# One tile of every 32 picked out of an on-chip copy of the node table, in the last two gather passes

### Which function is being tuned?

```python
h = relu(layernorm(x)); x = x + L0(h)      # 8 relations mixed from 4 bases, edges weighted
h = relu(layernorm(x)); x = x + L1(h)      # one weighted mean over incoming edges
h = relu(layernorm(x)); x = x + L2(h)      # two relational layers, 10 relations each:
def _rgcn_layer(x, src, dst, edge_type, w_rel, root, bias):
    seg = dst * NUM_REL + edge_type
    xs = x[src]
    sums = segment_sum(xs, seg, num_segments=N * NUM_REL)
    cnt = segment_sum(ones(seg.shape), seg, num_segments=N * NUM_REL)
    mean = (sums / maximum(cnt, 1.0)[:, None]).reshape(N, NUM_REL, -1)
    return einsum('nrd,rdo->no', mean, w_rel) + x @ root + bias
h = relu(layernorm(x)); x = x + L3(h)      # mean of incoming rows, two products, row norm
```

### Which lines change?

In bodies 1 to 22 of passes 2 and 3, one tile of the 32 (slot 9 of the second half of the body, turn 12) is no longer gathered: 22 gathers of each pass are left out. In its place the rows are selected on chip. ScalarE copies the table of the pass once, at its start, into free places of the chip's memory (in pass 2 into hb, in pass 3 into three pieces). For a selected tile VectorE spreads its 128 source indices over 128 columns, TensorE turns them, and VectorE copies them back, so that every partition holds the row of indices. Then, for each of the 25 blocks of the table, VectorE compares that row with the block's node numbers (a 128x128 one-hot in f32) and TensorE adds one-hot times block into one bank. The 25 are spread over the turns 12 to 15 of one body and 0 to 6 of the next, two or three in each; a ring of four one-hots lies between the engines. ScalarE copies the bank to where the group's product reads it (turn 8). The products of a block wait for that copy, since both use bank 7. The last one begun in a pass is not used. In pass 2 body 0 is taken out of the loop.

```diff
+MADE_AT = 4
+MADE_RING = 4
+MADE_FROM, MADE_END = 12, 6
...
+        hi_col = sb("hi_col", [P, NB])
+        src_wide = weight[:, 0:P]
+        src_rows = weight[:, P:2 * P]
+        made_oh = weight[:, 2 * P:(2 + MADE_RING) * P].rearrange("p (s e) -> p s e", s=MADE_RING)
+        made_msg = type10[:, 4 * P:5 * P]
+        src_bank, made_bank = bank[4][:, 3 * P:4 * P], bank[7][:, 3 * P:4 * P]
+        made_slot = MADE_AT * GT + GT - 1
...
+        early_part = agg[:, R2 * RW:col_small].bitcast(F32)
+        def table_block(k, i):
+            if k == 2:
+                return hb[:, i, :]
+            place = i
+            for part in (early_part, local, type10):
+                n = part.shape[1] // F
+                if place < n:
+                    return part[:, place * F:(place + 1) * F]
+                place -= n
...
                         for j in range(GT):
                             s = u * GT + j
+                            if made and s == made_slot:
+                                continue
                             gather(pool, msg[:, s, :],
                                    stage[:, u // PAIR, s % (PAIR * GT):s % (PAIR * GT) + 1],
                                    tables[1 if k == 3 else 0]).then_inc(gathered[s], 16)
+                if k == 0:
+                    with pool.Fori(0, ITER) as i:
+                        ring_turns(i, False)
+                else:
+                    with pool.Fori(0, 4) as i:
+                        ring_turns(i, False)
+                    with pool.Fori(0, NB - 3) as j:
+                        ring_turns(2 * j + 4, False)
+                        ring_turns(2 * j + 5, True)
+                    ring_turns(ITER - 1, False)
         def pool_general(pool):
             for n, (k, _, relations, before) in enumerate(ROUNDS):
...
+        def made_turns(b, u):
+            first, last = (isinstance(b, int) and b == e for e in (0, NB - 2))
+            return MADE_FROM - 4 <= u <= BODY and not last, u <= MADE_END and not first
+        def made_blocks(begins, ends, u):
+            t, turns = (u - MADE_FROM) % BODY, MADE_END + BODY - MADE_FROM + 1
+            return range(t * NB // turns, (t + 1) * NB // turns) if begins and u >= MADE_FROM or ends else []
...
+        def act_copy_table(act, k):
+            act.wait_ge(h_done, k * NB + 1)
+            if k == 2:
+                act.activation(hb[:, 0:NFULL, :], h2[:, 0:NFULL, :], ACT.Copy).then_inc(table_copied, 1)
+            else:
+                i = 0
+                for part in (early_part, local, type10):
+                    n = min(part.shape[1] // F, NFULL - i)
+                    act.activation(part[:, 0:n * F].rearrange("p (b f) -> p b f", f=F), h2[:, i:i + n, :],
+                                   ACT.Copy).then_inc(table_copied, 1)
+                    i += n
+            act.activation(table_block(k, NFULL)[0:NREST, :], h2[0:NREST, NFULL, :],
+                           ACT.Copy).then_inc(table_copied, 1)
+        def act_made(act, k, b):
+            act.wait_ge(made_mm, NB * b + NB * (GATHER[k] - 1) * (NB - 2))
+            act.sem_inc(act_go, 1)
+            act.activation(made_msg, made_bank, ACT.Copy).then_inc(made_ready, 1)
...
                 for u in range(RING):
                     if b is not None:
                         act_finish(act, k, b, first_turn + u)
+                        if k and first_turn + u == MADE_END + 2 and not (isinstance(b, int) and b == 0):
+                            act_made(act, k, b)
                     act_build(act, k, g + u + LAG, u + LAG)
                     if u == 0 and flushes is not None:
...
                         act_root4(act, j - 1)
                     if u >= 2 and u % 2 == 0:
                         act_row(act, j, u // 2 - 1)
+                    if u == MADE_END + 2 and not (isinstance(j, int) and j == 0):
+                        act_made(act, k, j)
                     stage_turn(BODY * j + HEAD, u)
             for u in range(HEAD):
...
-        def pe_group(pe, k, g, u, ring_no, parity, carry):
+        def pe_made(pe, k, b, u):
+            q0 = (GATHER[k] - 1) * (NB - 2)
+            begins, ends = made_turns(b, u)
+            if begins and u == MADE_FROM - 3:
+                pe.wait_ge(src_wide_ready, b + (q0 + 1))
+                if k == 3:
+                    pe.wait_ge(root4_added, b + (0 if isinstance(b, int) and b == 0 else 1))
+                pe.matmul(src_bank, src_wide, ident[:, :], start=True, stop=True).then_inc(src_turned, 1)
+            if begins and u == MADE_FROM:
+                pe.wait_ge(table_copied, 2 if k == 2 else 6)
+                pe.wait_ge(comb_done, b + (k * NB + 2))
+                if not (isinstance(b, int) and b == 0):
+                    pe.wait_ge(made_ready, b + (GATHER[k] - 1) * (NB - 3))
+            for i in made_blocks(begins, ends, u):
+                m, n = rows(i), NB * q0 + (i + 1 if begins else i + 1 - NB)
+                pe.wait_ge(made_oh_ready, NB * b + n)
+                pe.matmul(made_bank, made_oh[0:m, i % MADE_RING, :], table_block(k, i)[0:m, :],
+                          start=(i == 0), stop=(i == NB - 1)).then_inc(made_mm, 1)
+        def pe_group(pe, k, g, u, ring_no, parity, carry, made=None, place=None):
...
-                pe.wait_ge(gathered[s], ring_no * 16 + 16 * (gi * ITER + 1))
+                rows_of = msg[:, s, :]
+                if s == made_slot and made is not None:
+                    pe.wait_ge(made_ready, made + (gi - 1) * (NB - 3))
+                    rows_of = made_msg
+                elif s == made_slot:
+                    skipped = max(gi - 1, 0) * (NB - 3)
+                    pe.wait_ge(gathered[s], (ring_no if place is None else place) * 16 + 16 * (gi * ITER + 1 - skipped))
+                else:
+                    pe.wait_ge(gathered[s], ring_no * 16 + 16 * (gi * ITER + 1))
-                last = pe.matmul(ps[:, 0:n], msg[:, s, :], hot, start=(j == 0), stop=(j == GT - 1))
+                last = pe.matmul(ps[:, 0:n], rows_of, hot, start=(j == 0), stop=(j == GT - 1))
...
+            if not (isinstance(b, int) and b == 0):
+                pe.wait_ge(src_copied, ((b if not isinstance(b, int) else min(b, NB - 2)) +
+                                        (GATHER[k] - 1) * (NB - 2)))
...
+            if k >= 2 and not (isinstance(b, int) and b == 0):
+                pe.wait_ge(made_ready, ((b if not isinstance(b, int) else min(b, NB - 3)) +
+                                        (GATHER[k] - 1) * (NB - 3)))
...
+                    if k and b is not None:
+                        pe_made(pe, k, b, first_turn + u)
...
+        def dve_made(dve, k, b, u):
+            q0 = (GATHER[k] - 1) * (NB - 2)
+            begins, ends = made_turns(b, u + 1)
+            if begins and u == MADE_FROM - 4:
+                t = GT * BODY * b + (GT * (BODY + HEAD + RING) + made_slot)
+                dve.tensor_copy(src_wide, src[:, bass.ds(t, 1)].broadcast_to([P, P])).then_inc(src_wide_ready, 1)
+            if begins and u == MADE_FROM - 2:
+                dve.wait_ge(src_turned, b + (q0 + 1))
+                dve.sem_inc(dve_go, 1)
+                dve.tensor_copy(src_rows, src_bank).then_inc(src_copied, 1)
+                dve.wait_ge(src_copied, b + (q0 + 1))
+            for i in made_blocks(begins, ends, u + 1):
+                m, n = rows(i), NB * q0 + (0 if begins else -NB) + (i + 1 - MADE_RING if i >= MADE_RING else 0)
+                if not (isinstance(b, int) and NB * b + n == 0):
+                    dve.wait_ge(made_mm, NB * b + n)
+                    dve.sem_inc(dve_go, 1)
+                dve.tensor_scalar(made_oh[0:m, i % MADE_RING, :], src_rows[0:m, :], hi_col[0:m, i:i + 1], None,
+                                  ALU.is_equal).then_inc(made_oh_ready, 1)
...
                         finish(b, u)
                     dve_build(dve, k, g + u + LAG, u % RING + LAG)
                     dve_add(dve, k, g + u, u % RING, places[u])
+                    if k and b is not None:
+                        dve_made(dve, k, b, u)
                     if k == 3 and b is not None and not (isinstance(b, int) and b == 0):
                         if u == 7:
                             dve_root4(dve, b - 1)
```

More of the change, by code:

```diff
@@ L313, in graph_layers @@
         prod_done = sem("prod_done")
+        table_copied = sem("table_copied")
+        src_wide_ready = sem("src_wide_ready")
+        src_turned = sem("src_turned")
+        src_copied = sem("src_copied")
+        made_oh_ready = sem("made_oh_ready")
+        made_mm = sem("made_mm")
+        made_ready = sem("made_ready")
         comb_done = sem("comb_done")
@@ L571, in pool_fast, with ring_turns @@
                     pool.wait_ge(stored, 16 * NB * gi)
-                with pool.Fori(0, ITER) as i:
+                def ring_turns(i, made):
                     for u in range(RING):
@@ L612, in _ @@
                 pool.memset(other_slot[:, b:b + 1], 0.0).then_inc(pool_prep, 1)
```

(32 more changed lines are left out.)

### What did one profiled run look like?

One profiled execution on the slowest core, in us unless ns is written; L12 is line 12 of the kernel. 1 busy time (PEld: TensorE's weight loads), 2 busy tenths in 40 slices (PEclk: granted clock), 3 DMA queues, 4 the chain that ended last, 5 costly groups with the idle time before them and its releaser, 6 DMA issues.

```text
span 3292.6 us, 69331 instructions
## 1 busy us (share of the span) xinstructions
PE 2447.0 (74%) x11440; PEld 1768.2 (54%) x11441; DVE 1927.8 (59%) x6918; ACT 1649.1 (50%) x4467; POOL 2260.5 (69%) x2379
## 2 busy tenths in 40 slices
PE   2988999899899987667666666665666666666666
PEld 2666666666666444555555555553444444444444
DVE  6666767666666235556565565553555555555556
ACT  3766666666666126667776676671222222222223
POOL 4777777777776007777777777775777777777771
PEclk9998999999999986676676667665667676777766
DMA  4666565656776952222222222221212122121221
GB/s 137 116 111 103 114 112 114 111 108 114 126 157 123 286 162 54 54 53 54 53 53 54 53 54 53 53 51 50 53 53 52 52 53 53 53 52 52 53 53 32
DMA packets 278998, 271.10 MB, mean 82 GB/s; under 512 B 203798, under 2 KB 220704, under 8 KB 278816
## 3 DMA queue, kind: packets, MB, share of 16 engines
q0 software_dynamic: 75264, 154.29, 21.6%
q1 hardware_dynamic: 203680, 116.24, 14.7%
HBM read 203.75 MB, written 66.61 MB: 82 GB/s over the span
## 4 chain that ended last, share of the span: by engine, by line
PE 34%; POOL 23%; issue 19%; DMA 12%; DVE 5%; ACT 3%; ACTq 2%; DVEq 1%; POOLq 0%; SPq 0%; PEldq 0%
POOL work L563 23%; PE bank L1017 12%; DMA work<-node_table,stage 11%; PE bank L994 9%; PE bank L1199 4%; PE bank L1059 4%; DVE agg L1512 3%; PE bank L1022 1%; ACT agg L700 1%; PE bank L1123 1%; PE bank L1000 1%; ACTq L689 1%; ACT stage L725 1%; PE bank L1054 1%; DMA adjacency_weights<-agg 1%
## 5 line engine op out<-in xcount | busy, mean ns | idle before, releaser
L563 POOL DMA_INDIRECT work<-node_table,stage x2352 | 2249.6, 956 | 965.3 <-issue 836.1
L994 PE MATMUL bank<-work 128*128 128x140 f32 (+1 forms) x4704 | 1133.8, 361 | 647.8 <-DMA work<-node_table,stage 321.4
L994 PEld LDWEIGHTS bank<-work 128*128 128x128 f32 x4704 | 837.8, 236 | 903.7 <-DMA work<-node_table,stage 329.2
L1017 PE MATMUL bank<-agg 128*128 128x350 f32 (+1 forms) x2352 | 828.6, 465 | 0.6
L700 ACT ACTIVATE agg<-iota,agg 128x128 f32<-128x128 f32 x1580 | 539.5, 390 | 192.0 <-issue 177.0
L1459 DVE TENSOR_TENSOR agg<-agg,bank 128x140 f32 (+1 forms) x1176 | 317.1, 270 | 508.7 <-PE bank L994 461.3
L1426 DVE TENSOR_SCALAR work<-iota,key 128x140 f32<-128x140 f32 x1580 | 413.6, 303 | 308.3 <-issue 218.3
L718 ACT ACTIVATE agg<-bank 128x350 f32 x784 | 369.8, 472 | 366.3 <-PE bank L1022 193.8
L1443 DVE TENSOR_SCALAR agg<-iota,agg,weight 128x350 f32<-128x350 f32 x790 | 344.5, 478 | 250.4 <-PE bank L1022 215.6
L1017 PEld LDWEIGHTS bank<-agg 128*128 128x128 f32 (+1 forms) x2352 | 370.0, 171 | 122.3 <-issue 10.2
L710 ACT ACTIVATE agg<-agg,cols 128x256 f32<-128x256 f32 (+1 forms) x790 | 401.6, 508 | 29.5
(11 more groups left out here) (169 smaller groups left out, 1636.7 us busy)
## 6 DMA issues: line engine op xcount, KB each, us to landing
adjacency_weights<-agg SPq DMA_DIRECT2D x245, 240.0 KB
agg<-adjacency_weights SPq DMA_DIRECT2D x30, 1280.0 KB, 6.5
work<-node_table,stage POOLq DMA_INDIRECT x2352
agg<-in_logits SPq DMA_DIRECT2D x1, 3920.0 KB, 15.3
node_table<-work SPq DMA_DIRECT2D x48, 64.0 KB
out<-x SPq DMA_DIRECT2D x6, 256.0 KB
node_table<-hb SPq DMA_DIRECT2D x4, 320.0 KB
agg<-adjacency_weights SPq DMA_DIRECT2D x5, 132.5 KB, 3.3
```

The costliest lines, as they stand in the source:

```text
L563: return pool.indirect_dma_start(dst, None, table, bass.IndirectOffsetOnAxis(ap=index, axis=0))
L994: last = pe.matmul(ps[:, 0:n], msg[:, s, :], hot, start=(j == 0), stop=(j == GT - 1))
L1017: last = pe.matmul(pa, lo, a, start=(j == 0), stop=(j == GT - 1 and carry is None))
```

### How long did it take before?

| | before |
|---|---|
| median of 3 runs (lowest, highest) | 3287.79 us (3280.98, 3292.47) |
| the profiled execution's own time, its span | 3294.48 us, 3292.6 us |
| busy: TensorE, VectorE, ScalarE, GpSimd | 74%, 59%, 50%, 69% |
| chain that ended last: TensorE, GpSimd, issue, DMA, VectorE | 34%, 23%, 19%, 12%, 5% |

### Faster or slower?

The kernel now needs 1.4% more time.

| | before | after |
|---|---|---|
| median of 4 runs each (lowest, highest) | 3286.98 us (3280.98, 3292.47) | 3330.83 us (3323.14, 3339.58) |
| the profiled execution's own time, its span | 3294.48 us, 3292.6 us | 3329.49 us, 3327.7 us |
| busy: TensorE, VectorE, ScalarE, GpSimd | 74%, 59%, 50%, 69% | 75%, 65%, 50%, 67% |

The ratio is 1.0135 (95% interval 1.0104 to 1.0166): the changed kernel is slower by 44 us.

The account below looks back on a forecast made before the run. GpSimd's gather issue was taken to bound passes 2 and 3, 3237 us at best. Pass 3 saving about 20 us and pass 2 about 10, less some startup, gave likeliest 3260 us, range 3232 to 3335.

Parts of the forecast that it names:

- Gathers set the pace, and 44 of them are worth 55 us: Passes 2 and 3: GpSimd's gather issue paces both; each gather left out saves 1.26 us, 44 save 55 us.
- Pass 3 keeps most of its saving, about 20 us: Pass 3: VectorE is less busy, with about 2 us more room, so about 20 us is saved.
- Pass 2 saves about 10 us: Pass 2: with VectorE at 39.3 us against 39.0 us of 31 gathers, about 10 us is saved.
- starved time to fill: TensorE, pass 2: its 3.8 us per body waiting for gathered rows is filled first by the new matmuls.
- "No slack" on VectorE in pass 2: VectorE, pass 2: 31.5 us per body plus about 7.8 new makes 39.3, against 39.0 us of 31 gathers.
- The matmuls are paid back in part by the clock: TensorE: 25 matmuls cost 11.1 us per body; denser work should raise the granted clock and pay part back.
- The way to the other side: One-hots, matmuls and node block's chain add up, not overlap: body 41.5 us, total 3345 us; slower by over 0.3%: 0.34.

### Why was the prediction wrong?

The change made the kernel 44 us slower (3286.98 to 3330.83 us, ratio 1.0135), where 3260 us was forecast, a gain of 28. (3330.83 us lies inside the stated range of 3232 to 3335, near its upper end and on the side of a loss.) The main cause is one new wait in pass 2. A body below is the stretch of 32 tiles, about 40 us, in which one node block is finished; 22 bodies of each pass are changed. The ten node products on TensorE (turn 9) wait for ScalarE's copy of the selected rows, since both use bank 7; the copy stands in turn 8 behind eight register loads, in which ScalarE does nothing else for 2.3 us; and TensorE stood still for 2.6 us a body. With that copy moved ahead of the loads, and nothing else changed, the wait was 0.6 us, a body of pass 2 took 40.3 us instead of 43.4, and the kernel 3263.26 us, 0.9909 of the kernel before.

- **Gathers set the pace, and 44 of them are worth 55 us.** Right. With the gathers left out and no selection at all the kernel took 3240.95 us against 3294.99, 54 us less.
- **Pass 3 keeps most of its saving, about 20 us.** Right. Its body went from 40.0 to 39.0 us, and the selection in pass 3 alone gave 3274.02 us, 21 us under the kernel before.
- **Pass 2 saves about 10 us.** This is the step that failed. Its body went from 40.25 to 43.4 us, some 69 us lost. The sum compared engines by their time: VectorE at 39.3 us of work (its own rows give 39.5) for a body that 31 gathers would pace at 39.0, TensorE with starved time to fill. It had no term for a wait between engines that was not there before, although the diff has it in plain sight (a wait on `made_ready` in front of the products, and the copy in turn 8). The products head the serial part of a body: nothing on TensorE runs past them, VectorE's eleven-step combining follows them, and ScalarE stages the next indices only after the groups behind them. A wait there is added to the body, not hidden in it: taking 2.0 us of it away made the body 3.1 us shorter. GpSimd then stood 5.8 us a body for indices, where it had waited 0.5.
- **"No slack" on VectorE in pass 2.** The outcome is near it, but not by this count, and it was then priced as a gain of 10 us all the same. With the copy ahead of the loads the body of pass 2 still took 40.3 us for 31 gathers: GpSimd no longer sets the pace there, TensorE waits for no gathered row, and the selection in pass 2 gains nothing. VectorE was not full. Its busy time had grown by 4.9 us a body (23.9 to 28.8), where 7.8 was forecast, and with the 6.6 us put down to its own issue that is 35.4 of 40.3 us. TensorE waited 7.4 us a body for one-hots; the longest of these waits, 5.0 us in the body looked at, lies over VectorE's eleven steps for the node block, where TensorE had waited 4.0 us in the kernel before. With the copy a turn earlier the kernel took 3276.36 us, and with 21 of 25 one-hots cut to one column besides, 3267.40; the intervals of the two overlap, but in their traces pass 2 is 10 us shorter with the narrow ones. What holds the rest of the 0.7 us a body (39.6 us with no selection) was not settled; the 25 matmuls were never taken out alone.
- **The matmuls are paid back in part by the clock.** Right. TensorE's mean granted clock in pass 2 rose from 0.69 to 0.84 of full speed, and a matmul with a gathered tile fell from 390 to 323 ns. The selection's own matmuls took 193.3 us in 800, 10.5 us a body, and TensorE's busy time grew by only 2.2 us a body (27.7 to 29.9), not the 11.1 us that were forecast at the old clock. The forecast had tied the clock to the busy share (0.97 at 87%, 0.68 at 67%), and that tie did not hold: the busy share of these 800 us stayed at 69%.
- **The way to the other side: one-hots, matmuls and the node block's chain add up, a body of 41.5 us, 3345 us.** The direction and nearly the time came true, but by luck, by another way: pass 3 did not slow at all, and pass 2 slowed by more, through the copy. Slower had been given a chance of 0.34; with an unpriced wait at the head of that chain it should have had the larger share, and the 3345 us lay outside the forecast's own range.

The Trainium skill, page "PSUM — Partial Sum Buffer", section "Engine vs sequencer instructions", says that ScalarE's queue is strictly first in, first out. The trace agrees: in one body of the kernel after TensorE had finished the last of the 25 matmuls at 1804.80 us, and the copy of their bank started at 1809.71, behind ScalarE's turn 7 and the eight loads.

### What carries over to other kernels?

When work is moved to idle engines, add up busy time only after the new semaphore waits have been listed one by one: for each, ask what stands ahead of the releasing instruction in its engine's queue, register loads included, and what stands behind the waiting one. A short copy that releases the head of a serial section belongs ahead of everything in its queue that can wait. The kernel before already shows the pattern: at turn 0 TensorE waits 3.7 us a body (72.8 us in 19 bodies) for ScalarE's copy of the block's nodes, and that copy stands behind the other eight register loads, with 51.6 us of ScalarE's own idle time before it. No run here moved it. And leaving the removed work out alone, with nothing in its place, gives the size of the prize (54 us here) before the replacement is judged.

### What did the runs show of the hardware that was not expected?

- Eight register loads with their checks held ScalarE for 2.3 us at a time (kernel after, pass 2: 40.1 us in 18 bodies before this copy). The load of the eight values took 0.55 us; after it one sequencer operation of 0.15 us began every 0.23 us, one for each register. They count as busy on no engine's row.
- A VectorE comparison of 128 partitions by one column took 205 ns, and one of 128 columns 286 ns in the kernel after and 308 ns in the kernel with the narrow ones: most of the price of these small instructions is not their columns.
- TensorE did 766 more matmul instructions in 800 us of pass 2 (3459 against 2693) at the same busy time, 550 us, as its mean granted clock rose from 0.69 to 0.84. The same ten products took 3.94 us at 0.62 in one body and, in the kernel with the copy ahead of the loads, 2.49 us at 1.00.
- Packets on the instruction queue q14 rose from 39 to 149 with the longer program. They are not the loss: the kernel with the copy moved ahead of the loads has 149 too, and took 3263.26 us.
